# Attention on one core: the fp16 high part of the softmax numerators, rounded by POOL from an fp32 exponential

**Profile.** How to read it: one execution, slowest core, us unless ns; L and a number is a source line. 1 busy time by engine, 2 the same in 40 slices (tenths; PEclk the granted TensorE clock), 3 DMA queues, 4 the chain that set the end, 5 groups by cost and what they waited for, 6 DMA issues and landing times. The chain is left out here.

```text
span 3876.6 us, 67268 instructions
## 1 busy us (share of the span) xinstructions
PE 3151.2 (81%) x22428; PEld 2345.2 (60%) x22429; DVE 1875.2 (48%) x4289; ACT 818.1 (21%) x1614; POOL 488.9 (13%) x252
## 2 busy tenths in 40 slices
PE   4999997779999999999994564937877887774786
PEld 3655564447778888788883453825654665553565
DVE  7677756651121111211118445175676676667342
ACT  1000001110010000100002331012643653452353
POOL 2010100000001010110106321101000000002222
PEclk7999998889999999999995786958877988885798
DMA  3011212001100000000011452010000000003575
GB/s 103 17 57 41 78 38 61 0 23 46 46 19 29 14 27 12 28 25 12 25 40 52 159 182 54 21 52 21 1 13 13 1 13 13 13 9 93 167 187 121
DMA packets 78451, 186.40 MB, mean 48 GB/s; under 512 B 8400, under 2 KB 49598, under 8 KB 75256
## 3 DMA queue, kind: packets, MB, share of 16 engines
q1 hardware_dynamic: 54902, 98.69, 8.0%
q10 hardware_dynamic: 13530, 50.47, 4.8%
q0 software_dynamic: 9888, 35.49, 3.9%
HBM read 138.33 MB, written 50.10 MB: 49 GB/s over the span
## 5 line engine op out<-in xcount | busy, mean ns | idle before, releaser
L1426 PE MATMUL ps<-whi,hT_hi 128*125 128x384 f16 (+1 forms) x1840 | 619.7, 337 | 25.8 <-DVEq L1229 13.1
L1427 PE MATMUL ps<-wlo,hT_hi 128*125 128x384 f16 (+1 forms) x1840 | 618.8, 336 | 0.0
L1428 PE MATMUL ps<-whi,hT_lo 128*125 128x384 f16 (+1 forms) x1840 | 618.1, 336 | 0.0
L1501 PE MATMUL ps<-y_hi,adj 125*125 125x384 f16 (+1 forms) x1500 | 496.3, 332 | 20.4 <-DVE y_lo L1008 20.4
L1502 PE MATMUL ps<-y_lo,adj 125*125 125x384 f16 (+1 forms) x1500 | 495.7, 331 | 0.0
L430 POOL CAST whi<-wraw 128x2304 f16<-128x2304 f32 (+4 forms) x40 | 85.1, 2128 | 2321.8 <-PE ps L1428 2226.2
L1019 DVE SCALAR_TENSOR_TENSOR acc<-ps,inv_cnt,acc 125x384 f32 (+1 forms) x180 | 115.1, 640 | 521.2 <-PE ps L1502 521.2
L1426 PEld LDWEIGHTS ps<-whi,hT_hi 128*125 (+1 forms) x1840 | 253.0, 138 | 96.0 <-issue 26.5
L1427 PEld LDWEIGHTS ps<-wlo,hT_hi 128*125 (+1 forms) x1840 | 253.3, 138 | 65.2 <-issue 0.6
L1428 PEld LDWEIGHTS ps<-whi,hT_lo 128*125 (+1 forms) x1840 | 252.9, 137 | 64.7
L767 ACT ACTIVATE p<-ps 125x500 f32<-125x500 f32 x300 | 263.0, 1028 | 0.0
(11 more groups left out here) (279 smaller groups left out, 6457.2 us busy)
## 6 DMA issues: line engine op xcount, KB each, us to landing
wraw<-in_rel SPq DMA_DIRECT2D x6, 1568.0 KB, 7.0
wraw<-in_wi SPq DMA_DIRECT2D x8, 1152.0 KB, 5.5
w_raw<-in_wo SPq DMA_DIRECT2D x8, 1152.0 KB
wraw<-in_w SPq DMA_DIRECT2D x8, 1152.0 KB, 5.7
w_raw<-in_w SPq DMA_DIRECT2D x8, 1152.0 KB
wraw<-in_rel SPq DMA_DIRECT2D x6, 1344.0 KB, 6.2
wraw<-in_rel SPq DMA_DIRECT2D x6, 1152.0 KB, 5.5
token_rows<-packed_rows SPq DMA_DIRECT2D x20, 336.0 KB
```

What stands on the lines that cost most here:

```text
L1426: pe.matmul(p, xh, wh, start=first, stop=False)
L1427: pe.matmul(p, xh, wl, start=False, stop=False)
L1428: return pe.matmul(p, xl, wh, start=False, stop=last)
L1501: pe.matmul(ps[:TP, 2 + u, 0:Oc], x, ys_hi[:TP, s, 0:Oc], start=(s == 0), stop=False)
```

**Starting point.**

| | before |
|---|---|
| median of 3 runs | 3873.42 us |
| the profiled execution's own time | 3878.5 us |
| its span | 3876.6 us |
| TensorE busy | 3151.2 us, 81% |
| VectorE busy | 1875.2 us, 48% |
| ScalarE busy | 818.1 us, 21% |
| POOL busy | 488.9 us, 13% |
| mean granted TensorE clock | 0.877 |

**Task.**

```python
q, k, v = (qkv[0], qkv[1], qkv[2])
attn = jax.nn.softmax(jnp.einsum('bhqd,bhkd->bhqk', q, k) * scale, axis=-1)
o = jnp.einsum('bhqk,bhkd->bqhd', attn, v).reshape(Bx, Nx, C)
x = x + (o @ proj_w.T + proj_b)
```

**Patch.** ScalarE takes one exponential per chunk, into p32. POOL copies p32 to fp16 as p_hi and signals p_high; it takes over the wait for pv_full, which frees the buffer. VectorE's subtraction waits for p_high in place of exp_done. POOL's splitting of weights is arranged around the new copies: the piece of queries and keys before the loop, that of the projection behind it.

```diff
--- before.py
+++ after.py
@@ -513,8 +513,20 @@
             power("n3", rstd)
             power("n4", rstd)
             split_to(proj_pieces[0])
-            for j in range(HEADS // 2 - 1):
-                split_to(proj_pieces[j + 1])
+            for j in range(HEADS // 2):
+                if j + 1 < HEADS // 2:
+                    split_to(qk_pieces[j + 1])
+                for qc in range(NT // 2):
+                    for h2 in range(2):
+                        n = 10 * j + 2 * qc + h2
+                        pool.wait_ge(sem("pv_full"), 2 * n + 2)
+                        for kp in range(5):
+                            pool.wait_ge(sem("exp_done"), 5 * n + kp + 6)
+                            pool.tensor_copy(p_hi[:TP, h2, 2 * kp:2 * kp + 2, 0:QC],
+                                             p32[:TP, (5 * h2 + kp) % 4, :].rearrange("p (a b) -> p a b", b=QC)
+                                             ).then_inc(sem("p_high"), 1)
+                if j + 1 < HEADS // 2:
+                    split_to(proj_pieces[j + 1])
             power("n5", rstd)
             move_rows("m1")
 
@@ -756,13 +768,9 @@
                 with act.Fori(0, NT // 2) as qc:
                     for h2 in range(2):
                         n = 10 * j + 2 * qc + h2
-                        act.wait_ge(sem("pv_full"), 2 * n + 2)
                         for kp in range(5):
                             p = ps[:TP, kp, 0:2 * QC]
                             act.wait_ge(sem("s_full"), 5 * n + kp + 1)
-                            act.activation(p_hi[:TP, h2, 2 * kp:2 * kp + 2, 0:QC], p.rearrange("p (a b) -> p a b", b=QC),
-                                           ACT.Exp, scale=HD ** -0.5).then_inc(sem("p_high"), 1)
-
                             act.wait_ge(sem("p_low"), 5 * n + kp + (1 if 5 * h2 + kp < 2 else -1))
                             act.activation(p32[:TP, (5 * h2 + kp) % 4, :], p,
                                            ACT.Exp, scale=HD ** -0.5).then_inc(sem("exp_done"), 1)
@@ -1309,7 +1317,7 @@
                 def p_low_parts(qc, h2):
                     n = 10 * j + 2 * qc + h2
                     for kp in range(5):
-                        dve.wait_ge(sem("exp_done"), 5 * n + kp + 6)
+                        dve.wait_ge(sem("p_high"), 5 * n + kp + 1)
                         dve.tensor_tensor(p_lo[:TP, h2, 2 * kp:2 * kp + 2, 0:QC],
                                           p32[:TP, (5 * h2 + kp) % 4, :].rearrange("p (a b) -> p a b", b=QC),
                                           p_hi[:TP, h2, 2 * kp:2 * kp + 2, 0:QC],
```

**Outcome.** Run time went up by 0.66%.

| | before | after |
|---|---|---|
| median | 3873.42 us (5 runs, 3869.06 to 3881.08) | 3897.49 us (5 runs, 3894.78 to 3908.11) |
| ratio to before | | 1.0066, 95% interval 1.0051 to 1.008 |
| the profiled execution's own time | 3878.5 us | 3894.78 us |
| its span | 3876.6 us | 3893.0 us |

A forecast was written before the change was run, and what follows sets the result against it. The prediction took POOL's copy and VectorE's subtraction, in turns at 1.28 us a chunk, to bound the loop: 90 us more, plus 18 us over 60 groups, makes 108 us slower, 3982 us, range 3925 to 4050.

The forecast's parts named there:

- ScalarE set the pace before: Loop over chunks: ScalarE busy 48.21 of 49 us, 0.98 us a chunk, which the change halves to about 0.49.
- POOL's copy and the subtraction of two SBUF operands exclude each other: Loop over chunks: VectorE's low-part subtraction and POOL's new copy each wait for the other to finish, so they take turns.
- each pair costs the sum of both records: Each chunk: 0.68 + 0.60 = 1.28 us; three hundred chunks make 384 us in place of 294, 90 us more.
- reciprocals, scalings and hand-overs add 0.3 us a group: VectorE, each of 60 groups: some 0.9 us, only partly hidden behind POOL's copies, adds 0.3 us, 18 us.
- the change would bring the kernel to 3842 us if the two engines did not exclude each other: Strongest way to the other side: loop falls to TensorE's 0.85 us a chunk; chance of faster by over 0.3% 0.07.
- TensorE may be granted less clock: TensorE, with more idle time, may get less clock, lengthening the upper side of the range; no separate size given.
- The longer chain of exponential, copy and subtraction: Experiments' rival for the loop: this chain, through a ring of four fp32 buffers, sets the pace; no chance given.

**Why the direction was right and the size was not.**

The main cause of the 24 us is that POOL's copy and VectorE's subtraction can't both read SBUF. (A chunk is 125x500 scores, a group five chunks, a loop ten groups, and there are six loops.) The change freed ScalarE as meant (it falls from 48 to 28 us busy in a loop of fifty chunks), but the copy that replaced the second exponential stretched the subtraction beside it from 678 to 946 ns on average, and VectorE, which in the steady loop waits for no other engine, became the limit at 1.07 us a chunk, where ScalarE had set 0.96. With only the subtraction's second operand moved from SBUF to PSUM, the copy and all waits kept, the kernel took 3807.43 us: exclusion costs 90 us, and without it the same change would have been 66 us faster than before.

**That ScalarE set the pace before: right.** It was busy 48.21 of 49 us. With one exponential a chunk and the copy left out altogether the kernel took 3813.23 us, 60 us less than before, and TensorE was busy 38.65 of 40 us.

**That POOL's copy and the subtraction of two SBUF operands exclude each other: right.** This was read from two chance meetings in the trace of before, a POOL cast of 2.31 us in place of 1.46 beside a two-operand subtraction, and a VectorE copy of 2.38 us that ended just after POOL's instruction. In those meetings the two instructions had no tensor in common, so it is not one shared buffer that the engines dispute. Two runs confirm both halves. With the subtraction's second operand from PSUM the copy's and the subtraction's records were 603 and 671 ns; with a POOL memset of the same elements, which reads nothing, the subtraction was 674 ns and the kernel took 3805.37 us. The Trainium skill states this in "SBUF — State Buffer", section "Who interferes with whom": a VectorE instruction with two SBUF inputs contends with a GpSimd instruction that reads SBUF, and not with one that only writes it. The runs agree, 946 against 674 ns.

**That each pair costs the sum of both records, 0.68 + 0.60 = 1.28 us, for all 300 chunks: this step failed.** In strict alternation a pair starts every 1.0 us. A record is longer than what it denies the other: back to back, subtractions start every 0.59 us though each record is 0.67 to 0.68, copies every 0.55 though each is 0.60, and even 0.59 + 0.55 = 1.14 us is more than the 1.0 us of an alternating pair. So part of each record lies under the other's. The size of that part stood in the trace of before, in the same two meetings, once the VectorE copy's length alone is set beside them:

```profile
2692.13 0.37 DVE L1290 COPY k_b<-k_a 64x832 f16<-64x832 f16 x1 [2.35 <-ACT qk L745]
```

The POOL cast, started at 2692.55, ended at 2694.86, 1.32 us after VectorE's subtraction (2693.54), where its record alone is 1.46 us. The VectorE copy ended at 2698.26, 0.23 us after POOL's subtraction (2698.03), where it takes 0.37 us alone. Both times the one that waited needed 0.14 us less than its whole record, and 1.28 - 2 x 0.14 = 1.00 us is what a pair measured. Nor did all pairs collide: while VectorE was at its reciprocals POOL made copies unhindered, and some subtractions then ran at 0.59 us; 78 of the 300 subtractions and 102 of the 300 copies have a record as short as alone. Ten chunks took 4.87 + 3.65 = 8.5 us of subtraction where 12.8 had been forecast, and over all six loops that is about 129 us: 84 from the pair's price (300 x 0.28), the rest from chunks that did not meet.

**That reciprocals, scalings and hand-overs add 0.3 us a group, 18 us in all, as the rest of their 0.9 us hides behind POOL's copies: too low.** VectorE is the limit, so all its work counts: 1.19 + 1.01 = 2.2 us for two groups and not 0.6, 48 us more in all. The two errors together are the 80 us between 402 us forecast for the six loops and the 6 x 53.7 = 322 us measured. They have opposite signs, and the forecast's direction owes something to luck: with the subtractions at their measured 8.52 us for ten chunks, 256 us in all, and its own 18 us for the rest, the sum would have been 20 us below the 294 us of before, and so a faster kernel.

**That the change would bring the kernel to 3842 us if the two engines did not exclude each other: the size missed.** It rested on TensorE's busy 0.85 us a chunk and on nothing changing outside the loops. Without exclusion the loop took 8.2 us for ten chunks, and the kernel 3805 to 3813 us in three runs: with the operand in PSUM, without the copy, and with a memset in its place.

**That TensorE may be granted less clock: not so over the whole kernel.** The mean granted clock is 0.879 in the profiled execution after and 0.877 before.

**The longer chain of exponential, copy and subtraction as the cause: not so.** With five fp32 buffers in place of four, which lets ScalarE run further ahead, the kernel took 3892.78 us, only 5 us less than after. With one operand of the subtraction in PSUM the chain was as long as in the kernel after, and the 90 us of exclusion were gone.

**What stays open.** The loops grew by 29 us and the kernel by 24. Between the loops 3.6 us came back; these stretches took from 82.4 us at a granted clock of 0.77 to 85.8 us at 0.72 (84.2 to 84.5 us at 0.76 before), and no run isolated a reason. Nor does a run show what an instruction does in the 0.14 us that the other does not wait for.

**What to carry to other kernels.**

Before an elementwise operation goes to an idle POOL, look at what VectorE does beside it: if POOL's instruction reads SBUF and VectorE's reads two operands there, the two take turns, and an engine with 23% to spare, as VectorE had, can become the limit. Reading one of the operands from PSUM, where it already lies there, or giving POOL only writes, avoids it. Price the turns by the distance of starts in a stretch where both are busy, not by the sum of two records; here the two chance meetings in the trace of before gave the same price, by how long the one that waited still ran after the other had ended. Count how many instructions will really meet, and add all other work of the engine that becomes the limit.

**What the runs showed of the hardware.**

- Exclusion between POOL and VectorE is one of reads: 946 ns mean for the subtraction beside a copy, 674 ns beside a memset, 671 ns beside a copy but with one operand in PSUM.
- It is not a full serialization of what the records show: a pair took 1.0 us, with records of 0.68 and 0.60 us alone. The page "SBUF — State Buffer" of the Trainium skill, section "SBUF: two separate sides", says that whoever starts first holds the shared pair for the whole instruction. The measured 1.0 us shows that less than the two whole records is taken in turns, by 0.14 us for each of them.
- While waiting, both engines' records grow (on average from 678 to 946 ns for the subtraction, and to 878 ns for the copy, 603 ns without exclusion), so mutual waiting shows as busy time: VectorE's busy time in a loop rose from 38 to 50 us with the same instructions.
